# Top-2 expert stage: combine matrix before the places, b2 products on both sides of the row map

**Profile.** One profiled execution on the slowest core, in us unless ns is written; L12 is line 12 of the kernel. 1 busy time (PEld: TensorE's weight loads), 2 busy tenths in 40 slices (PEclk: granted clock), 3 DMA queues, 4 the chain that ended last, 5 costly groups with the idle time before them and its releaser, 6 DMA issues. The chain is left out here.

```text
span 893.4 us, 16006 instructions
## 1 busy us (share of the span) xinstructions
PE 813.0 (91%) x5183; PEld 701.0 (78%) x5183; DVE 687.2 (77%) x1456; ACT 568.1 (64%) x1207; POOL 351.0 (39%) x404
## 2 busy tenths in 40 slices
PE   4898999999658999999999999999885899999995
PEld 3776788888546788887888788887663799999995
DVE  5775898888896887778778787877777488888882
ACT  2113332322228998889888898888853387777772
POOL 2100122223254564566545564465011344455423
PEclk9998999999889999999999999999997599999998
DMA  6001011110100010001100100000005678799832
GB/s 225 1 1 35 19 53 53 35 53 18 47 1 1 24 48 1 1 1 29 44 1 1 42 1 1 2 1 1 1 25 212 205 228 227 190 249 229 227 54 25
DMA packets 24249, 58.38 MB, mean 65 GB/s; under 512 B 5160, under 2 KB 11696, under 8 KB 23664
## 3 DMA queue, kind: packets, MB, share of 16 engines
q1 hardware_dynamic: 18128, 48.56, 16.9%
q0 software_dynamic: 5760, 7.87, 5.6%
q10 hardware_dynamic: 288, 1.05, 0.4%
HBM read 51.43 MB, written 6.03 MB: 64 GB/s over the span
## 5 line engine op out<-in xcount | busy, mean ns | idle before, releaser
L1320 DVE TENSOR_TENSOR PT_lo<-bank,PT_hi 128x384 fp32r<-128x384 f32 (+1 forms) x128 | 79.4, 621 | 39.3 <-ACT PT_hi L1048 39.2
L1041 ACT ACTIVATE probs<-probs,exp_rtotal 128x384 f32<-128x384 f32 (+1 forms) x128 | 85.8, 670 | 18.1 <-DVE exp_rtotal L1327 18.1
L1034 ACT ACTIVATE probs<-bank,exp_bias,r 128x384 f32<-128x384 f32 (+1 forms) x128 | 92.9, 726 | 4.2
L1313 DVE TENSOR_REDUCE negmax<-bank 128x1 f32<-128x384 f32 (+1 forms) x128 | 79.4, 621 | 11.2 <-PE bank L1148 9.7
L1592 POOL DMA_INDIRECT out_x<-d_y_rows,d_scatter_index x30 | 50.8, 1693 | 91.1 <-DVE d_y_rows L1807 86.6
L957 POOL TENSOR_TENSOR r<-means,c_minus_half 128x6 f32<-128x6 f32 x32 | 45.9, 1435 | 85.4 <-DVE means L1277 85.4
L1788 DVE TENSOR_TENSOR d_w_lo<-d_w_raw,d_w_hi 128x1024 fp32r<-128x1024 f32 x60 | 73.4, 1226 | 7.3 <-ACT d_w_hi L1621 6.7
L1048 ACT ACTIVATE PT_hi<-bank 128x384 fp32r<-128x384 f32 (+1 forms) x128 | 69.2, 541 | 12.1 <-PE bank L1157 12.0
L1157 PE MATMUL bank<-ident,probs 128*128 128x128 f32 x448 | 70.5, 274 | 1.8 <-ACT probs L1041 1.8
L88 PE MATMUL bank<-d_hT_of_slot_hi,d_w_lo 128*128 128x256 f32 x240 | 69.6, 290 | 2.7 <-DVE d_hT_of_slot_lo L1798 2.7
L948 POOL TENSOR_TENSOR squares<-q_rows 128x512 f32<-128x512 f32 x32 | 34.0, 1062 | 91.3 <-ACT kv_rows L999 90.4
(11 more groups left out here) (270 smaller groups left out, 2823.9 us busy)
## 6 DMA issues: line engine op xcount, KB each, us to landing
d_w_raw<-in_wd SPq DMA_DIRECT2D x60, 512.0 KB, 4.7
b_w_raw<-in_wb SPq DMA_DIRECT2D x17, 384.0 KB, 3.1
c_w_raw<-in_wqkv SPq DMA_DIRECT2D x4, 1024.0 KB, 4.9
c_wo_raw<-in_wo SPq DMA_DIRECT2D x4, 512.0 KB, 3.7
ctxT_raw<-in_ctxT ACTq DMA_DIRECT2D x2, 512.0 KB, 6.8
x<-in_x SPq DMA_DIRECT2D x2, 512.0 KB, 7.0
h_rows<-h SPq DMA_DIRECT2D x2, 512.0 KB, 5.2
out_x<-x SPq DMA_DIRECT2D x1, 1024.0 KB, 8.0
```

The costliest lines, as they stand in the source:

```text
L1034: act.activation(probs[:, slot, 0:keys], banks[slot][:, 0:keys], ACT.Exp, bias=bias[:, slot:slot + 1], scale=r[:, b % 4, n % 2, n // 2:n / ...
L1041: act.activation(probs[:, slot, 0:keys], probs[:, slot, 0:keys], ACT.Copy, scale=rtotal[:, slot:slot + 1]).then_inc(s["probs_ready"], 1)
L1313: v.tensor_reduce(negmax[:, slot:slot + 1], banks[slot][:, 0:keys], AX_X, ALU.max, negate=True).then_inc(s["negmax_done"], 1)
L1320: v.tensor_tensor(PT[1][at], banks[2 + j][:, 0:kt * P].rearrange("p (k n) -> p k n", k=kt), f32(PT[0][at]), ALU.subtract).then_inc(s["pT_l ...
```

**Timings so far.**

- time, median of 3 runs: 898.89 us
- the profiled execution's own time: 895.24 us
- its span, first to last instruction: 893.4 us
- mean granted TensorE clock: 0.966
- busy: TensorE / VectorE / ScalarE / GpSimd: 813.0 / 687.2 / 568.1 / 351.0 us

**Task.**

```python
x = inputs.reshape(-1, inputs.shape[-1])            # 1024 tokens, 256 wide, layer-normed
gate_probs = jax.nn.softmax(x @ gate_w + gate_b, axis=-1)
weights, selected = jax.lax.top_k(gate_probs, K)    # K = 2 of E = 8
weights = weights / jnp.sum(weights, axis=-1, keepdims=True)
comb = jnp.zeros((n, E), x.dtype).at[jnp.arange(n)[:, None], selected].set(weights)
h = jax.nn.gelu(jnp.einsum('nd,edf->enf', x, w1) + b1[:, None, :])
expert_out = jnp.einsum('enf,efd->end', h, w2) + b2[:, None, :]
out = jnp.einsum('ne,end->nd', comb, expert_out)
```

**Modification.** The combine matrix is made before the places on VectorE. TensorE transposes it right after the ranks, and multiplies the first of four pairs of b2 products ahead of the row map, the other three after the row weights. ScalarE copies the transposed matrix before it splits any weight piece. On VectorE the split of the weights into high and low values moves from `weights()` into `place_weights()`, which now runs before `row_tokens()`, and the first b2 addition follows the row tokens.

```diff
-            ranks row_tokens combineT row_weights b2_of_tiles0 b2_of_tiles2 b2_of_tiles4 b2_of_tiles6""".split())}
+            ranks combineT b2_of_tiles0 row_tokens row_weights b2_of_tiles2 b2_of_tiles4 b2_of_tiles6""".split())}
...
             act.activation(warm[:], ident[:, 0:1], ACT.Gelu_apprx_tanh)
-            split_w(0)
-            split_w(1)
             act.wait_ge(s["route_matmuls"], routed["combineT"])
             for half in range(2):
                 act.activation(logitsT[:, half], banks[6 + half][0:ED, :], ACT.Copy).then_inc(s["combineT_copied"], 1)
-            split_w(2)
-            split_w(3)
+            for q in range(4):
+                split_w(q)
             turn_hi(0)
...
+            def sum_b2(i):
+                for t in (2 * i, 2 * i + 1):
+                    pe.wait_ge(s["combineT_copied"], t // HT + 1)
+                    ins = pe.matmul(banks[2 + i][:, t % 2 * D:t % 2 * D + D],
+                                    logitsT[:, t // HT, t % HT * P:t % HT * P + P], start.b2[:],
+                                    start=t % 2 == 0, stop=t % 2 == 1, skip_group_check=True)
+                ins.then_inc(s["route_matmuls"], 1)
...
+            pe.wait_ge(s["combine_ready"], 1)
+            for t in range(TILES):
+                ins = pe.transpose(banks[6 + t // HT][0:ED, t % HT * P:t % HT * P + P], combine[:, t, :], ident[:])
+            ins.then_inc(s["route_matmuls"], 1)
+            sum_b2(0)
             for u in range(PICKS):
                 if u % (PICKS // 2) == 0:
                     pe.wait_ge(s["placed"], 2 * u // PICKS + 1)
                 ins = pe.matmul(banks[1][:, 0:ROWS], row_hit[:, u, :], tile_token[:, u],
                                 start=u == 0, stop=u == PICKS - 1)
-            ins.then_inc(s["route_matmuls"], 1)
-            pe.wait_ge(s["combine_ready"], 1)
-            for t in range(TILES):
-                ins = pe.transpose(banks[6 + t // HT][0:ED, t % HT * P:t % HT * P + P], combine[:, t, :], ident[:])
             ins.then_inc(s["route_matmuls"], 1)
             pe.wait_ge(s["placed"], 3)
...
             ins.then_inc(s["route_matmuls"], 1)
-            for t in range(TILES):
-                pe.wait_ge(s["combineT_copied"], t // HT + 1)
-                ins = pe.matmul(banks[2 + t // 2][:, t % 2 * D:t % 2 * D + D],
-                                logitsT[:, t // HT, t % HT * P:t % HT * P + P], start.b2[:],
-                                start=t % 2 == 0, stop=t % 2 == 1, skip_group_check=True)
-                if t % 2:
-                    ins.then_inc(s["route_matmuls"], 1)
+            for i in range(1, 4):
+                sum_b2(i)
...
             def weights():
...
-                own.tick(v.tensor_copy(weight_hi[:], weight[:]))
-                own.settle(v)
-                own.tick(v.tensor_copy(values[:, :, 0], f32(weight_hi[:])))
-                own.tick(v.tensor_tensor(values[:, :, 1], weight[:], f32(weight_hi[:]), ALU.subtract))
...
             def place_weights():
+                own.tick(v.tensor_copy(weight_hi[:], weight[:]))
+                own.settle(v)
+                own.tick(v.tensor_copy(values[:, :, 0], f32(weight_hi[:])))
+                own.tick(v.tensor_tensor(values[:, :, 1], weight[:], f32(weight_hi[:]), ALU.subtract))
+                own.settle(v)
                 wide = [P, PICKS, 2, ROWS]
...
             weights()
+            combined()
             places()
-            combined()
+            place_weights()
             row_tokens()
-            place_weights()
+            add_b2(0)
             w_lo(0)
             w_lo(1)
             row_weights()
-            for i in range(4):
+            for i in range(1, 4):
                 add_b2(i)
             w_lo(2)
             w_lo(3)
```

**Predicted.** The prediction took TensorE to bound this stretch of the top-2 stage, on both sides of one wait. 1.71 + 1.78 - 0.1 = 3.4 us off 898.9 gave 895.5 us; it predicted 895.6 us, range 894.2 to 897.6 us.

**After the run.** Run time stayed within half a per cent, down by 0.45%.

| | before | after | ratio, 95% interval |
|---|---|---|---|
| time, median, first comparison (5 and 5 runs) | 899.37 us | 894.23 us | 0.9955 [0.9938, 0.9973] |
| time, median, second comparison (19 and 10 runs) | 898.71 us | 894.92 us | 0.9957 [0.9941, 0.9973] |
| profiled execution, its own time / its span | 895.24 / 893.4 us | 894.02 / 892.1 us | |
| from the last h subtraction (L193, second pair) to the first expert product (L88) | 32.23 us | 28.57 us | |
| from there to the last slot's results (`d_y_rows`) | 169.42 us | 169.99 us | |

By the second comparison the change is faster by 2.4 to 5.3 us of 898.71 us, under 1%. The last h subtraction is VectorE's making of the low part of h ahead of the second half of the last block's logits (`hT_lo`); the change touches nothing that runs before it.

What follows compares the result with a forecast made beforehand.

Steps and rivals of the forecast that it cites:

- TensorE has 5.47 us of idle time ahead of the row map, and the moved work fits: Top-2 stage, before the row hits: transposes (1.71 us) and two b2 products (1.78 us) fit TensorE's idle 5.47 us, ScalarE's copy included.
- The wait for the placed weights doesn't return: Behind the row map: row-weight values, made ahead of the row tokens, are done before it ends, so no wait (old placing 691.23).
- The row map starts 0.1 us later, since VectorE makes the combine matrix first: Ahead of the row map: VectorE makes the combine matrix before the places but gives up the weight split there; 0.1 us delay.
- TensorE's half-clock time behind the start of the expert products stays at 4.6 us, so the whole gain reaches the end: Start of the expert products: full clock comes 4.6 us after they begin, as before, so all 3.4 us reach the end.

**Why the prediction held, and which of its steps was off.**

The main cause of the gain is that two pieces of TensorE's work in the routing of the last block moved from the busy side of a wait to its idle side: the transposes of the combine matrix, 1.71 us, and the first two b2 products, 1.71 us (the b2 part of the chain of waits fell from 7.13 to 5.42 us). The first expert product starts 3.66 us sooner after the last h subtraction, 28.57 us for 32.23 us. Forecast were 895.6 us and a range of 894.2 to 897.6 us; measured were 894.23 us, 0.03 us inside the range's lower end, and 894.92 us in a second comparison. Below, the stretch is the time from the start of the last h subtraction (VectorE's last work ahead of the second half of the last block's logits, before anything that the change touches) to the start of the first expert product.

- **TensorE has 5.47 us of idle time ahead of the row map, and the moved work fits.** Right. Transposes and products filled it, with ScalarE's copy between them, down to three gaps of 1.55 us in all, and the row map was not late: it began 12.38 us into the stretch for 12.49 us. With the first b2 pair alone put back behind the row weights, the stretch grew by 1.70 to 1.75 us, in two profiles of it against two of the change. The transposes were worth 1.56 us: the stretch was 31.88 us with VectorE's new order alone and 30.32 us with the transposes early as well and the b2 pair still late. The forecast had 1.71 us for them and 1.78 us for the pair.
- **The wait for the placed weights doesn't return.** Right, and it hangs on VectorE's new order. With the weights placed behind the row tokens again, TensorE stood for 2.16 us ahead of the row weights and the stretch went from 28.57 to 30.96 us. In the kernel before, the transposes stood between the two chains of small matmuls and covered that wait (they ended at 691.33 us, the placing at 691.23 us). VectorE's order alone, without TensorE's, was worth 0.35 us there, and its time can't be told from before (ratio 0.9993, interval 0.9979 to 1.0007).
- **The row map starts 0.1 us later, since VectorE makes the combine matrix first.** Wrong in sign, and small. The row hits began 11.10 us into the stretch for 11.21 us, and the row weights took 3.44 us of the chain for 3.58 us: 0.25 us gained where 0.1 us was charged. So the sum came to 3.66 us and not to 3.4 us. Told from kernel to kernel, the same 3.66 us are 0.35 us for VectorE's order, 1.56 us for the transposes and 1.75 us for the b2 pair.
- **TensorE's half-clock time behind the start of the expert products stays at 4.6 us, so the whole gain reaches the end.** This step failed. It was 5.8 and 5.4 us in two profiles of the change, 4.6 and 4.0 us in two of before. The products started sooner, but more of them ran at half clock, and at the last slot's results 3.1 and 3.0 us of the 3.66 and 3.61 us were left (198.56 and 198.47 us for 201.65 and 201.44 us). Between the first expert product and these results TensorE had no gap (169.42 us busy of 169.42 before, 169.99 of 169.99 after). With half of the half-clock time taken off, this part took 167.1 to 167.3 us in all eight profiles (of the kernel before, the change and three kernels between them), and from there to the end of the span it was 18.1 to 18.3 us: what reached the last result reached the end.

What was wrong in that step is that the lag was taken to follow the start of the products. The granted clock fell to half 5.4 to 7.1 us into the stretch, and it rose 30.7 us after the fall in all three profiles with TensorE's old order and 27.3 us after it in all five with the transposes early, although the products started anywhere from 21.5 to 24.3 us after the fall in those five. So moving the b2 pair ahead of the row map won 1.70 to 1.75 us at the first product but 0.6 to 0.9 us at the last result, over two profiles of each. An earlier start did not always lose: with the transposes early and the pair late the products started 1.91 us sooner than before, had 3.4 and 3.5 us of half clock behind that start, and the last result came 2.1 to 2.5 us sooner. The gain at the end thus rests in part on the half-clock time being 3.4 us shorter in all than before (estimate: 3.4 us more of it behind the start of the products would have cost half, 1.7 us); why it was shorter with TensorE's new order no run shows.

What stays open is the size in the measured times. By the medians of two comparisons the change took 5.1 and 3.8 us less, with ratios of 0.9955 and 0.9957; the traces account for 3.0 us, or 0.9967. Both intervals, 0.9938 to 0.9973 and 0.9941 to 0.9973, hold that value. Both traces of the kernel before come from executions below its medians (895.24 us for 898.89, 895.72 us for 897.15) with a mean granted clock of 0.966, the highest on record for it, while those of the change lie near its own (894.02 us for 894.23, 895.77 us for 894.92). Where a usual execution of before loses its further time, in the stretch, behind it or ahead of it, no trace shows. Ahead of it is possible: the start of the stretch moved by up to 4.2 us between eight profiles (672.97 to 677.16 us).

The prediction charged nothing for a longer half-clock time, which cost 0.6 us, charged 0.35 us too much for VectorE's order and counted 0.07 us too much for the b2 pair; by the traces 3.0 us stand against the forecast 3.4. That these errors partly cancel is luck, not a step of the prediction.

**What to carry to other kernels.**

Where an engine stands idle in the middle of a serial stretch, look behind the wait for work whose inputs were ready before it: here 3.4 us of small matmuls moved across, and the time to the first expert product shortened by that and 0.25 us more. Check what the moved work had been covering where it stood: its old place hid a wait of 1.6 us (the row map ended at 689.62 us, the weights were placed at 691.23 us), and a wait of 2.16 us showed as soon as the weights were placed in the old order. And take the clock behind the stretch into the sum as a separate term: as long as the rise doesn't follow the start, an earlier start at half clock is worth half, as 1.7 us of it here left 0.6 to 0.9 us. Whether the rise stays where it was has to be read from a profile of the changed kernel.

**What the runs showed of the hardware that was not expected.**

- The rise of TensorE's clock did not follow the start of the expert products. In the five profiles with the transposes early, the products started 28.57, 28.62, 30.32, 30.32 and 30.96 us after the start of the last h subtraction and ran at half clock for 5.8, 5.4, 3.4, 3.5 and 3.0 us: full clock came 33.7 to 34.3 us after that start each time. With TensorE's old order, start and half-clock time add up to 36.2 to 36.8 us. The distance from the fall of the clock in the routing to its rise is more even still: 27.3 us in each of the five and 30.7 us in each of the three. The Trainium skill, "TensorE: Matmul & The Clock Gate", section "What's actually happening", says that the clock's activity window runs freely and that the point of change depends on where in it the first matmul lands. The profiles agree in so far as the rise came at no fixed time after the first expert product; why it came 27.3 us after the fall with one order and 30.7 us with the other they don't show.
- TensorE ran the row map, the transposes, the row weights, the b2 products and the first slot's transposes at half clock throughout, although by the profile it was busy without a gap for 17 us there, and the clock rose only within the expert products. In the kernel before:

```profile
686.03:703.07 17.04, 17.04 (x60) 13.56 (x60) 8.77 (x16) 3.07 (x4) 8.95 (x8) 0.50 0.40 123
```
